# Two of eight heads per half cross over to the other half of the array in a 64x64 matrix iteration

### Which function is being tuned?

```python
def _iterative_inv(K, n_iter=6):
    I = jnp.eye(K.shape[-1], dtype=K.dtype)
    denom = jnp.max(jnp.sum(K, axis=-2), axis=-1)[..., None, None]
    V = K.swapaxes(-1, -2) / denom
    for _ in range(n_iter):
        KV = K @ V
        V = 0.25 * V @ (13.0 * I - KV @ (15.0 * I - KV @ (7.0 * I - KV)))
    return V
...
y = L @ (P @ (N @ v))          # P = _iterative_inv(softmax(q_l k_l))
```

### What does the change do?

`square` and `cube` use a new helper, `by_tile`. Of each half's eight heads, six are multiplied as before; the last two (q = 6 and 7) write their product to the partitions of the other half, so the tiles with rows s and columns 1-s have work too. The square of a crossed head thus lands in the other half and its cube brings it back. There VectorE could not add Y to a product on other partitions, so the term c·Y (in `square`), and S (in `cube`), is added by TensorE itself: one matmul per half with a scaled identity as weights and both crossed heads (144 columns) as moving data opens their sum in PSUM. VectorE's S and GpSimd's G cover six of the eight groups; a new step of ScalarE, `Sx`, copies the other two out of PSUM. The products of a stream now lie 86 columns apart, q = 0 to 5 in one bank and 6 and 7 in the next. `by_head` stays for `Y0`. The orders of SP, PE, ACT, POOL and DVE are new (the same steps plus `Sx`); unused code is dropped, and the semaphore `last_hc` is no longer one per stream.

```diff
+CROSS = 2
+LINE = NP - CROSS
+PITCH = -(-512 // LINE)
...
-DFT, DFTW = table_layout(("cos", C), ("sin", C), ("nsin", C), ("icos", C), ("insin", C))
+DFT, DFTW = table_layout(("cos", C), ("sin", C), ("nsin", C), ("icos", C), ("insin", C),
+                          ("eye_sq", NL), ("eye_cube", NL))
...
+    same = p[:, None] % NL == np.arange(NL)[None, :]
+    put_dft("eye_sq", same * Y_IN_S)
+    put_dft("eye_cube", same / -SS_IN_Y)
...
+        def product(b):
+
+            return banks(b, 2, 2).rearrange("p e m -> p (e m)")[:, 0:NP * PITCH].rearrange("p (q m) -> p q m", m=PITCH)
...
+            def by_tile(b, a, eye, done):
+
+                pe.sem_inc(heads_go, 1)
+                own = [(s, q) for q in range(LINE) for s in range(2)]
+                crossed = [(s, q) for q in range(LINE, NP) for s in range(2)]
+
+                def straight():
+                    if own:
+                        s, q = own.pop(0)
+                        h = slice(s * NL, (s + 1) * NL)
+                        pe.matmul(product(b)[h, q, 0:ZC], a[b][h, q, 0:NL], a[b][h, q, :], start=True, stop=True)
+                for s in range(2):
+                    h, o = slice(s * NL, (s + 1) * NL), slice((1 - s) * NL, (2 - s) * NL)
+                    pe.matmul(product(b)[o, LINE:NP, 0:ZC], wave(eye)[h, :], a[b][h, LINE:NP, :],
+                              start=True, stop=False)
+                for _ in range(2 * (LINE - CROSS)):
+                    straight()
+                for n, (s, q) in enumerate(crossed):
+                    h, o = slice(s * NL, (s + 1) * NL), slice((1 - s) * NL, (2 - s) * NL)
+                    straight()
+                    mm = pe.matmul(product(b)[o, q, 0:ZC], a[b][h, q, 0:NL], a[b][h, q, :],
+                                   start=False, stop=(q == NP - 1))
+                assert not own
+                mm.then_inc(done, 1)
...
-                by_head(b, Yz, Yz, 0, E["sq_ps"][b])
+                if j == 0:
+                    pe.wait_ge(I["ffn_in"], 16 * NFFN)
+                by_tile(b, Yz, "eye_sq", E["sq_ps"][b])
...
                 pe.wait_ge(E["S_ready"][b], j + 1)
+                pe.wait_ge(E["Sx_ready"][b], j + 1)
                 keep_busy(bank(b, 2), IDLE["cube"][NITER * b + j])
-                by_head(b, Sz, Sz, 0, E["cube_ps"][b])
+                by_tile(b, Sz, "eye_cube", E["cube_ps"][b])
...
+            def S_crossed(b, j):
+                act.wait_ge(E["sq_ps"][b], j + 1)
+                copy(Sz[b][:, LINE:, :], product(b)[:, LINE:, 0:ZC]).then_inc(E["Sx_ready"][b], 1)
...
-                pool.tensor_tensor(Gz[b][:, :, c0:ZC], Gz[b][:, :, c0:ZC], Sz[b][:, :, c0:ZC], ALU.subtract
+                pool.tensor_tensor(Gz[b][:, 0:LINE, c0:ZC], Gz[b][:, 0:LINE, c0:ZC], Sz[b][:, 0:LINE, c0:ZC], ALU.subtract
...
-                dve.scalar_tensor_tensor(out=Sz[b][:, :, :], in0=Yz[b][:, :, :], scalar=Y_IN_S,
-                                         in1=pairs(b)[:, :, 0:ZC], op0=ALU.mult, op1=ALU.add
+                dve.scalar_tensor_tensor(out=Sz[b][:, 0:LINE, :], in0=Yz[b][:, 0:LINE, :], scalar=Y_IN_S,
+                                         in1=product(b)[:, 0:LINE, 0:ZC], op0=ALU.mult, op1=ALU.add
...
-                    dve.scalar_tensor_tensor(out=Yz[b][:, :, :], in0=pairs(b)[:, :, 0:ZC], scalar=SS_IN_Y,
+                    dve.scalar_tensor_tensor(out=Yz[b][:, :, :], in0=product(b)[:, :, 0:ZC], scalar=SS_IN_Y,
```

More of the change, by code:

```diff
@@ L39 @@
 DRIVEN = ('DGGAAAAD', 'DAAAAAAD')
-MERGED = 8
 WIDE = 7
@@ L45 @@
     "SP": """
-        write_c/0 read_c.0/0 read_c.1/0 write_c/1 read_c.0/1 read_c.2/1 read_c.1/1 read_c.2/0 read_c.3/0
-        read_c.5/0 read_c.4/0 read_c.3/1 read_c.6/0 read_c.6/1 read_c.4/1 read_c.7/0 read_c.7/1 read_c.5/1
+        write_c/0 read_c.0/0 read_c.2/0 read_c.1/0 write_c/1 read_c.4/0 read_c.0/1 read_c.3/0 read_c.1/1
+        read_c.5/0 read_c.2/1 read_c.6/0 read_c.3/1 read_c.5/1 read_c.6/1 read_c.4/1 read_c.7/1 read_c.7/0
     """,
@@ L50 @@
         xn/0 xn/1 landmarks/0 K/0 v/0 landmarks/1 N.0/0 v/1 N.1/0 K/1 N.0/1 NT.0/0 N.1/1 NT.1/0 sums/0 NT.0/1
[L51 to L59, removed]
+        N_values/0 NT.1/1 w/0 sums/1 N_values/1 Y0/0 w/1 turn_weights/0 square.0/0 L.0/0 cube.0/0 Y0/1
@@ new lines @@
+        fold_back/0 square.1/0 square.0/1 fold_projections/0 cube.1/0 cube.0/1 L.0/1 square.1/1 square.2/0
+        cube.1/1 cube.2/0 LT.0/0 square.2/1 square.3/0 L.1/0 cube.2/1 cube.3/0 LT.0/1 square.4/0 square.3/1
+        L.1/1 cube.3/1 cube.4/0 LT.1/0 square.4/1 square.5/0 L_sums/0 cube.5/0 cube.4/1 L_values/0 LT.1/1 proj/0
+        square.5/1 f/0 cube.5/1 L_sums/1 L_values/1 norm/0 fold_late/0 conv/0 proj/1 res/0 x2T/0 f/1 delta/0
+        bc/0 norm/1 conv/1 x2T/1 b.0/0 res/1 duT/0 b.7/0 bc/1 delta/1 drive.1/0 duT/1 sum.0/0 b.0/1 drive.2/0
@@ L60 @@
+        b.7/1 sum.1/0 drive.1/1 drive.3/0 sum.0/1 drive.2/1 drive.4/0 sum.2/0 drive.3/1 sum.1/1 drive.5/0
+        drive.4/1 sum.3/0 drive.6/0 sum.2/1 drive.5/1 sum.4/0 sum.5/0 sum.3/1 sum.4/1 drive.6/1 sum.6/0 skip/0
+        sum.5/1 turn_y/0 sum.7/0 skip/1 sum.6/1 out/0 turn_y/1 sum.7/1 g/0 out/1 g/1
     """,
     "ACT": """
-        rstd0/0 rstd0/1 xn/0 xn/1 landmarks/0 v/0 q/0 landmarks/1 K_exp/0 q/1 v/1 N.0/0 N.1/0 K_exp/1 NT.0/0
-        N.0/1 NT.1/0 N.1/1 NT.0/1 w/0 NT.1/1 w/1 Yc.0/0 turn_weights/0 Yc.0/1 Yc.1/0 L_sub.0/0 fold_back/0
@@ L64 @@
[L64 to L68, removed]
@@ L69 @@
-        decay.5/0 diag.6/0 decay.4/1 diag.5/1 decay.6/0 decay.7/0 decay.5/1 decay.6/1 diag.6/1 decay.7/1 yT/0
-        yT/1 out/0 out/1
+        rstd0/0 rstd0/1 xn/0 landmarks/0 q/0 xn/1 v/0 landmarks/1 K_exp/0 v/1 q/1 N.0/0 N.1/0 NT.0/0 K_exp/1
+        N.0/1 NT.1/0 N.1/1 NT.0/1 w/0 NT.1/1 w/1 Yc.0/0 Sx.0/0 turn_weights/0 fold_back/0 Yc.1/0 Sx.1/0 Sx.0/1
+        Yc.0/1 fold_projections/0 L_sub.0/0 Yc.1/1 Sx.1/1 Sx.2/0 Yc.2/0 LT.0/0 Sx.2/1 Yc.3/0 Sx.3/0 Yc.2/1
+        L_sub.0/1 LT.0/1 Sx.4/0 Yc.3/1 Sx.3/1 L_sub.1/0 Yc.4/0 LT.1/0 Sx.4/1 Sx.5/0 Yc.5/0 Yc.4/1 L_sums/0
@@ new lines @@
+        L_sub.1/1 Yc.5/1 proj/0 Sx.5/1 LT.1/1 stats/0 L_sums/1 norm/0 fold_late/0 conv/0 v_gate/0 res/0 proj/1
+        res_gate/0 x2T/0 delta/0 stats/1 soft/0 bc/0 norm/1 diag.3/0 decay.0/0 x2T/1 conv/1 v_gate/1 res/1
+        decay.1/0 res_gate/1 bc/1 delta/1 duT/0 soft/1 diag.4/0 diag.1/1 decay.0/1 duT/1 decay.2/0 decay.1/1
+        diag.2/1 decay.3/0 decay.2/1 decay.4/0 diag.3/1 diag.5/0 diag.4/1 decay.3/1 diag.6/0 decay.5/0 decay.4/1
+        diag.5/1 decay.6/0 decay.5/1 decay.7/0 diag.6/1 decay.6/1 decay.7/1 yT/0 yT/1 out/0 out/1
@@ L71 @@
     """,
     "POOL": """
-        K_sum/0 pickers/0 landmarks/0 K_sum/1 mamba_weights/0 landmarks/1 G.0/0 G.0/1 G.1/0 G.1/1 G.2/0 G.2/1
-        G.3/0 G.3/1 G.4/0 G.4/1 G.5/0 G.5/1 diag.1/0 diag.2/0 ffn1/0 ffn1/1 scan.0/0 scan.1/0 scan.0/1 scan.2/0
+        K_sum/0 landmarks/0 mamba_weights/0 K_sum/1 pickers/0 G.0/0 landmarks/1 G.1/0 G.0/1 G.1/1 G.2/0 G.3/0
+        G.2/1 G.3/1 G.4/0 G.5/0 G.4/1 G.5/1 ffn1/0 diag.1/0 ffn1/1 diag.2/0 scan.0/0 scan.1/0 scan.0/1 scan.2/0
         scan.1/1 scan.3/0 scan.2/1 scan.4/0 scan.3/1 scan.5/0 scan.4/1 scan.6/0 scan.5/1 scan.7/0 scan.6/1
@@ L78 @@
         x/0 x/1 xn/0 xn/1 pool/0 landmarks/0 pool/1 K/0 landmarks/1 K_sum/0 N.0/0 N.1/0 K/1 N.0/1 NT.0/0 N.1/1
[L79 to L86, removed]
+        NT.1/0 K_sum/1 sums/0 NT.0/1 NT.1/1 w/0 Y0/0 w/1 sums/1 S.0/0 L.0/0 cube.0/0 Y0/1 S.1/0 S.0/1 L_sub.0/0
+        cube.0/1 cube.1/0 S.1/1 S.2/0 L.0/1 cube.1/1 cube.2/0 L_sub.0/1 S.2/1 S.3/0 L.1/0 cube.3/0 cube.2/1
+        L_sub.1/0 S.3/1 S.4/0 L.1/1 cube.3/1 cube.4/0 L_sub.1/1 S.5/0 S.4/1 cube.5/0 L_sums/0 L_values/0
+        cube.4/1 proj/0 S.5/1 ffn1/0 stats/0 cube.5/1 norm/0 L_sums/1 conv/0 L_values/1 cut_v/0 proj/1 u/0
+        cut_res/0 ffn1/1 stats/1 sres/0 delta/0 norm/1 soft/0 conv/1 bc/0 cut_v/1 drive.0/0 u/1 cut_res/1
+        scan.0/0 sres/1 delta/1 bc/1 soft/1 scan.1/0 drive.0/1 scan.0/1 scan.2/0 scan.1/1 scan.3/0 scan.2/1
+        scan.4/0 scan.3/1 scan.5/0 scan.4/1 scan.6/0 drive.7/0 scan.5/1 scan.7/0 scan.6/1 drive.7/1 scan.7/1
+        gated/0 hc.7/1 out/0 gated/1 ffn2/0 out/1 ffn2/1
     """,
@@ L327, in hybrid_layer_kernel @@
             res_ps re_ready re_cut rgate_ready sres_ready dt_ps spe_ready spe_cut sp_ready delta_ready
-            bc_ps bc_hi bc_ready du_ready duT_ps duT_ready dA_both yT_part_ready ym_ready out_ps g_ps x4_ready""".split()
+            bc_ps bc_hi bc_ready du_ready duT_ps duT_ready last_hc yT_part_ready ym_ready out_ps g_ps x4_ready""".split()
         S = {n: sem(n) for n in once}
@@ L331, in hybrid_layer_kernel @@
         rs_ready = [sem(f"rs_ready{n}") for n in range(4)]
-        often = """N_ps N_max N_exp NT_ps NT_out NT_out_v Y_ready Yc_ready sq_ps S_ready G_ready cube_ps L_ps L_max L_sub L_exp
-            LT_ps LT_out c_written b_ps dA_ready diag_ready gdiag_ready dBu_ready h_ready hc_ready last_hc sum_ps""".split()
```

(13 more changed lines are left out.)

### Where does the old version spend its time?

How to read it: one execution, slowest core, us unless ns; L and a number is a source line. 1 busy time by engine, 2 the same in 40 slices (tenths; PEclk the granted TensorE clock), 3 DMA queues, 4 the chain that set the end, 5 groups by cost and what they waited for, 6 DMA issues and landing times.

```text
span 149.8 us, 3911 instructions; the slowest of 8 cores (147.2 to 149.8 us)
## 1 busy us (share of the span) xinstructions
PE 136.3 (91%) x1585; PEld 111.3 (74%) x1585; DVE 119.8 (80%) x213; ACT 89.6 (60%) x221; POOL 64.0 (43%) x59
## 2 busy tenths in 40 slices
PE   6689999999999999999996875958999999999991
PEld 2277877779977979978685554647688888998990
DVE  0745898479559778678978899799999999999963
ACT  3233698251550850444538995999999999950201
POOL 8000644703733247310000150414799899998000
PEclk9969999999999999999999999999999999999999
DMA  4687600000000000000000031008722065000001
GB/s 87 120 218 120 125 18 2 4 0 7 0 4 4 0 4 4 4 0 4 0 4 0 0 104 44 0 26 214 237 92 72 22 188 144 1 0 0 0 18 52
DMA packets 8049, 7.29 MB, mean 49 GB/s; under 512 B 2496, under 2 KB 5728, under 8 KB 8032
## 3 DMA queue, kind: packets, MB, share of 16 engines
q1 hardware_dynamic: 7888, 6.99, 18.6%
q10 hardware_dynamic: 144, 0.07, 0.2%
HBM read 6.76 MB, written 0.29 MB: 47 GB/s over the span
## 4 chain that ended last, share of the span: by engine, by line
PE 72%; DVE 14%; ACT 5%; issue 4%; DMA 2%; DVEq 0%
PE PS L520 18%; PE PS L686 11%; PE PS L720 7%; PE PS L557 3%; PE PS L473 3%; PE PS L483 3%; PE PS L563 3%; DMA xin<-in_L_attn_a_x 2%; DVE arena L1426 2%; PE PS L405 2%; PE PS L716 2%; ACT work L934 1%; PE PS L457 1%; PE PS L502 1%; PE PS L641 1%
## 5 line engine op out<-in xcount | busy, mean ns | idle before, releaser
L1146 POOL TENSOR_TENSOR arena<-arena,c_ring 128x1024 f32<-128x1024 f32 x15 | 35.1, 2362 | 14.9 <-DVE arena L1426 14.0
L1426 DVE TENSOR_TENSOR_SCAN arena<-arena,PS 128x1024 f32<-128x1024 f32 x16 | 35.9, 2277 | 0.7 <-PE PS L686 0.6
L520 PEld LDWEIGHTS PS<-work 64*64 64x64 f32 x832 | 27.2, 133 | 4.7 <-issue 4.2
L520 PE MATMUL PS<-work 64*64 64x72 f32 x832 | 29.1, 224 | 0.1
L1008 ACT ACTIVATE arena<-delta_all,negA 128x255 f32<-128x255 f32 x64 | 26.4, 492 | 0.0
L1119 POOL TENSOR_TENSOR work<-work 128x576 f32<-128x576 f32 (+1 forms) x12 | 14.7, 1228 | 27.1 <-DVE work L1256 20.8
L686 PE MATMUL PS<-arena 128*128 128x256 f32 x80 | 19.0, 384 | 0.2 <-DVE arena L1426 0.2
L686 PEld LDWEIGHTS PS<-arena 128*128 128x128 f32 x80 | 14.4, 190 | 3.0 <-issue 1.3
L829 ACT ACTIVATE work<-work 128x576 f32<-128x576 f32 (+1 forms) x12 | 7.3, 608 | 12.0 <-DVE work L1264 7.9
L829 ACT ACTIVATE arena<-PS 128x512 f32<-128x512 f32 (+1 forms) x12 | 8.9, 746 | 8.7 <-PE PS L720 6.3
L720 PE MATMUL PS<-tb,arena 128*128 128x128 f32 x112 | 13.9, 273 | 0.2 <-POOL arena L1146 0.2
(11 more groups left out here) (188 smaller groups left out, 251.2 us busy)
## 6 DMA issues: line engine op xcount, KB each, us to landing
c_ring<-c_dram SPq DMA_DIRECT2D x16, 256.0 KB, 3.7
df<-in_dft SPq DMA_DIRECT2D x1, 320.0 KB, 3.4
xin<-in_L_attn_a_x SPq DMA_DIRECT2D x2, 128.0 KB, 3.7
win<-in_L_attn_b_W_in SPq DMA_DIRECT2D x1, 256.0 KB, 6.1
convw_b<-in_L_attn_b_conv_w SPq DMA_DIRECT2D x1, 256.0 KB, 6.7
xT<-in_xT SPq DMA_DIRECT2D x2, 128.0 KB, 4.0
out_x<-m_xn SPq DMA_DIRECT2D x2, 128.0 KB, 1.8
wqkv<-in_L_attn_a_W_attn SPq DMA_DIRECT2D x1, 192.0 KB, 4.3
```

Of the source, the lines that this page charges most:

```text
L520: mm = pe.matmul(pairs(b)[h, q, c0:ZC], lhs[b][h, q, 0:NL], rhs[b][h, q, c0:ZC], start=True, stop=True)
L1146: pool.tensor_tensor(hc[b][:, k % 2].rearrange("p d n t -> p d (n t)"), hst[b][:, k % 2].rearrange("p d n t -> p d (n t)"), c_ring[b][:, k ...
L1426: dve.tensor_tensor_scan(flat(hst[b][:, k % 2]), flat(dA[b][:, k % 2]), flat(driven(b)), 0.0, ALU.mult, ALU.add).then_inc(E["h_ready"][b], 1)
```

### How fast was the old version?

| | us |
|---|---|
| time, median of 3 runs (149.8 to 150.96) | 150.16 |
| the profiled execution's own time | 151.57 |
| its span on the slowest core (cores 147.2 to 149.8) | 149.8 |
| TensorE matmul busy | 136.3 (91%) |
| VectorE busy | 119.8 (80%) |
| ScalarE busy | 89.6 (60%) |
| GpSimd busy | 64.0 (43%) |

### Faster or slower?

The edit saved 2.9% of the run time.

The changed kernel takes 145.69 us (median of 4 runs, 145.51 to 146.91), and the one before 150.16 us (149.8 to 150.96): the ratio is 0.971, with a 95% interval of 0.963 to 0.979. It is faster by 2.9%. All ratios here compare fast runs only, which leaves out a fourth run of the kernel before that was slow, at 155.97 us, and with which its median would be 150.56.

A forecast was written before the change was run, and what follows sets the result against it. The prediction took TensorE, never resting from 32 to 72 us, to bound the kernel: 24 product calls at 0.20 us less give 4.8 us, discounted by a third, so 147.0 us, between 144.0 and 152.0.

The forecast's parts named there:

- The cause: Inverse, 32 to 72 us: TensorE never rests; product helper has two tiles at work, 1.08 us a call, on 24 calls.
- The size of a call: Product helper on TensorE: six matmuls of 72 columns, 0.72 us, plus 18 at 9 ns, 0.16: 0.88 us instead of 1.08.
- the discount: A third off the 4.8 us, as no row shows matmuls closer than 63 ns; as a floor, 1.13 us a call, 151.5 us.
- The sum: TensorE's product calls: 0.20 us less each, times 24, is 4.8 us before the discount.
- The other worry: Both row halves writing one PSUM bank: twelve straight products take turns, 1.44 us a call, about 159 us; slower by over 1% 0.28.
- goes to the end almost undiminished: What one of the 24 product calls on TensorE gains or loses reaches the kernel's end almost in full.
- VectorE's sum: Sum of S shrinks from 0.75 to about 0.58 us; off the chain, pays nothing itself but keeps shorter calls fed.
- GpSimd's difference: Shrinks from 1.41 to about 1.05 us; off the chain, pays nothing itself but keeps shorter calls fed.
- The orders: The new written orders of the engines may give or cost half a microsecond.

### Why was the prediction right, and where it was off?

The forecast was 147.0 us (144.0 to 152.0) from 150.16; measured were 145.69 us, ratio 0.971.

**The cause.** The reason was the right one: TensorE has next to no pause in the inverse, its product call was bound by the fuller of the tiles at work, and moving two of eight heads to idle tiles shortens it. Two consecutive calls went from 2.15 to 1.66 us. Putting that length back by four redundant matmuls per call, with all else of the change kept, took the kernel to 152.11 us (ratio 1.007); the two-tile helper with all the new orders took 151.09 (1.0055), and from just ahead of the inverse to `delta` these two need 52.0 and 51.9 us (medians of the eight cores; the kernel before 51.1, the changed one 46.7); the four-tile helper with the old orders took 147.94 (0.98; 146.6 in its one execution without a clock dip).

**The size of a call** was estimated at 0.88 us, from two other four-tile steps: 1.66 ns a column, plus some 9 ns for each of 18 matmuls. It came out at 0.83 in a pair. With the column price kept (six rounds of 72 columns are 0.72 us) the extra per matmul was overrated: (0.83 - 0.72) / 18 is 6 ns. The calls made long again give about the same split: eight rounds are 0.96 us, and (1.08 - 0.96) / 22 is 5.5 ns. The Trainium skill ("TensorEngine Tiling (Array Packing)", Key Properties) says that different tiles load weights and multiply in parallel; the trace agrees, with two calls, 72 matmul records, in 1.66 us, where two tiles took 2.15 us for 64.

**The step that missed: the discount.** The sum was 24 calls at 0.20 us less each, 4.8 us. A third of it was struck off because no row showed matmuls closer than 63 ns. That was no floor. The 16 matmuls in 1.01 us that the figure came from were bound by their own columns and extras, and 18 matmuls in 0.83 us are 46 ns apart. Without the discount the forecast is 145.4 us, the measured time within 0.3. The other worry, that both row halves writing to one PSUM bank would make the straight products take turns (1.44 us a call, 159 us), also fell: both halves' straight heads lie in one bank and run together. They write to different partitions of it; where the two halves do meet on the same partitions, a straight and a crossed head, the change keeps them in different banks, which is what the pitch of 86 columns is for.

**The step that failed unnoticed: "goes to the end almost undiminished".** 24 calls at 0.245 us less are 5.9 us, and the kernel gained 4.3. The rest can be followed on core 0 of either profile, which has no dip. Its chain of waits before (start us, us, engine, tile, line, records), from `turn_weights` (L774), the step ahead of the inverse, to `delta` (L641), a step of stream 0 behind it; L570, the sums of L, begins where stream 0's last product ends:

```profile
27.33 0.22 PE PS L774 x2
...
28.22 0.84 PE PS L779 x3
...
38.37 0.22 PE PS L793 x2
...
62.23 1.86 PE PS L570 x32
...
78.38 1.75 PE PS L641 x7
```

After (L812 to L679; L547 is the start of the call that follows stream 0's last product):

```profile
27.49 0.22 PE PS L812 x2
...
28.39 1.06 PE PS L817 x4
...
35.63 0.42 PE PS L831 x2
...
58.14 0.05 PE PS L547
...
74.23 1.96 PE PS L679 x8
```

Stream 0's last product ends at 62.23 and at 58.14. From there to `delta` it took 16.15 us and takes 16.09, and from `delta` to the end of this core's span 68.8 and 69.2. So only what precedes stream 0's last product counts. Behind it TensorE reaches VectorE's first step sooner, 3.5 us after the product instead of 5.8 (at 61.7 and 68.1), but VectorE's own steps, a sum S of stream 1 among them, fill the difference. Three calls of stream 1 now lie behind that point, and the saving on those three, 0.7 us, pays nothing. (The old order had two there; the third was traded for the sums of L, 1.00 us, which now come ahead, so the trade itself is worth next to nothing.)

The remaining 1.0 us was lost ahead of it: from `turn_weights` to the end of that product 34.90 us went down to 30.65, 4.25 less, not the 5.2 that 21 shorter calls and the trade make. 0.4 us of this belongs to the new order and not to the calls: the last matmuls of `turn_weights` (L779, now L817) went from 0.84 to 1.06 us and `fold_projections` (L793, now L831) from 0.22 to 0.42, each of which has lost a neighbour on tiles of its own shape. With the products on two tiles under the new orders the two show the same 1.06 and 0.42. The rest lies mostly in three pairs of calls, which took 1.86, 1.81 and 1.99 us instead of 1.66, part of it idle time of TensorE (0.21 us in this stretch, 0.06 before); why the third pair pauses inside a call was not found. The two misses, a call's saving cut too low and no loss on the way allowed for, nearly cancelled: that the forecast came within 1.3 us is partly luck.

**The other terms.** VectorE's sum went from 752 to 601 ns (0.58 us had been said) and GpSimd's difference from 1410 to 1106 ns (1.05), and as forecast they bought nothing by themselves: with the calls long again they were still short and the time was back. The orders were given half a microsecond either way, which was too little: between `turn_weights` and `delta` they save 1.0 us with four tiles (47.7 to 46.7, medians of the eight cores) and cost 0.8 with two (51.1 to 51.9).

### What carries over to other kernels?

Where TensorE is busy without a pause and its matmuls use half the tiles of the array, count rounds on the fullest tile, not matmuls: 18 matmuls with six on the fullest tile beat 16 with eight, even though two of the 18 exist only to add a scaled copy of data that lies on the other half's partitions. When a step on the critical engine gets shorter, ask up to which of its calls the end still hangs on it, and remake the order of work: in the stretch that the new calls touch, they gained 3.3 us under the old order and 4.4 together with an order made for them. Don't take the closest spacing seen in a trace for a floor unless the instructions shown are too small for their own work to explain it.

### What did the runs show of the hardware?

A call costs more when the step after it uses another tile shape. The timeline of TensorE in the changed kernel (start us, us, line, shapes, records) with the first identity matmul of two neighbouring calls and the first matmul of the next step:

```profile
55.40 0.34 PE L547 MATMUL PS<-work,df 64*64 64x144 f32 x2
...
56.15 0.28 PE L547 MATMUL PS<-work,df 64*64 64x144 f32 x1
...
57.06 0.42 PE L608 MATMUL PS<-arena,heads_one 128*32 128x256 f32 x4
```

The first call holds the engine for 0.75 us, 21 ns a record, and the second, before a step of 128x32 tiles, for 0.91. By the chain of waits a call that stands alone between steps of other shapes takes 0.92 us, and one of a pair 0.83. The Trainium skill ("TensorEngine Tiling (Array Packing)", Key Properties) states that a change of tiling mode drains TensorE; 0.16 us is what it looks like here, but no run isolates it.

The Trainium skill ("TensorEngine Tiling (Array Packing)", Restrictions and Gotchas, Gotcha 1) says that different row tiles can't access one PSUM bank at the same time. Here the straight heads of both row halves write to one bank, on disjoint partitions, and keep their pace: with the redundant straight matmuls, sixteen of them a call into one bank and six more into the other, two calls took 2.16 us, and two calls of sixteen with the halves in different banks 2.15. For disjoint partitions the measurement decides.

In many executions of every kernel one or two of the eight cores show a mean granted clock of 0.989 and a span some 2 us longer. The slowest core of the profile before is one. Its matmul for k (two records) took 0.96 us at 9.85 us into the span, where core 4 of the changed kernel takes 0.49, and the slice of its page there shows a granted clock of 0.6, so part of it ran at 1.2 GHz. TensorE had just waited for VectorE twice, 1.29 and 0.40 us; but a core of the same execution without the dip had waited 1.08 and 0.41, and what tells the two apart was not found. Of 19 executions of the kernel before in the comparison with the experiments, 7 had such a core; they took 151.4 to 151.8 us. One more, at 154.55 us, had a core that lost more (0.966), and of the other 11 all but one took 149.6 to 150.3. As the metric is the slowest core, one such core sets it, and it is no part of what the change does.
